# A gate by tangent in the experts' tiles instead of a sigmoid gate between two layers

## The diff under test

The ScalarE gate of the middle is removed. In each expert tile ScalarE now takes tanh(y / 2) and VectorE multiplies (tanh + 1) by y in place, before the send; the middle scales by 0.5 in the addition to `x`. Of the middle's eight products, VectorE takes groups 0, 2, 4 and 6 instead of 0 and 4. Weight loads and TensorE's reuse of the accumulator wait for the sum (`e_sum_ok`), the send waits for the gated result (`e_y_ok`).

```diff
-BY_DVE = (0, 4)
+BY_DVE = (0, 2, 4, 6)
...
-    def gate(act, g):
-        r = g % loaded
-        act.wait_ge(y_in[r], 16 * (g // loaded + 1))
-        act.activation(y[r][:], y[r][:], ACT.Silu).then_inc(s["gate_ok"], 1)
...
     def multiply(pool, g):
         r = g % loaded
-        pool.wait_ge(s["gate_ok"], g + 1)
+        pool.wait_ge(y_in[r], 16 * (g // loaded + 1))
...
-            dve.tensor_tensor(R.x[:, group(g), :], R.x[:, group(g), :], y[g % loaded][:], ALU.add
-                              ).then_inc(s["x_ok"], 1)
+            dve.scalar_tensor_tensor(out=R.x[:, group(g), :], in0=y[g % loaded][:], scalar=0.5, in1=R.x[:, group(g), :],
+                                     op0=ALU.mult, op1=ALU.add).then_inc(s["x_ok"], 1)
...
+        def e_tanh_half(act, i):
+            n = pieces(ORDER0, i)
+            act.wait_ge(s["e_sum_ok"], i + 1)
+            wait_if(act, s["e_y_ok"], i - 1)
+            act.activation(e_tanh[i % 2][:, 0:n, :], e_y_out[i % XRING][:, 0:n, :], ACT.Tanh, scale=0.5
+                           ).then_inc(s["e_tanh_ok"], 1)
...
                 if i + 1 < e_tiles:
                     e_gelu(act, i + 1)
+                e_tanh_half(act, i)
...
             dve.tensor_tensor(e_y_out[r][:, 0:n, :], got, e_b_down[i % e_ahead][:].unsqueeze(1).to_broadcast([P, n, P]), ALU.add
-                              ).then_inc(s["e_y_ok"], 1)
+                              ).then_inc(s["e_sum_ok"], 1)
+
+        def e_gate_twice(dve, i):
+            n = pieces(ORDER0, i)
+            of = e_y_out[i % XRING][:, 0:n, :]
+            dve.wait_ge(s["e_tanh_ok"], i + 1)
+            dve.scalar_tensor_tensor(out=of, in0=e_tanh[i % 2][:, 0:n, :], scalar=1.0, in1=of, op0=ALU.add, op1=ALU.mult
+                                     ).then_inc(s["e_y_ok"], 1)
...
                     if at == 0:
                         measure(dve, g)
                     else:
                         close(dve, g)
+                e_gate_twice(dve, i)
```

More of the change, by code:

```diff
@@ L137, in middle @@
     s = {n: sem("m_" + n) for n in (
-        "tables_in", "gate_ok", "pool_prod", "dve_prod", "x_ok", "stats_ok", "mv_ok", "eps_ok", "rstd_ok", "shift_ok", "xn_ok",
+        "tables_in", "pool_prod", "dve_prod", "x_ok", "stats_ok", "mv_ok", "eps_ok", "rstd_ok", "shift_ok", "xn_ok",
         "turned", "xt_ok", "gated", "steps", "mask_ok", "ranked", "placed", "owned", "cleared", "logits_ok", "sel_ok", "diff_ok", "exps", "weight_ok",
@@ L255, in scalar @@
     def scalar(act):
-        for g in range(loaded):
-            gate(act, g)
         for g in range(NG):
-            if g and g + loaded - 1 < NG:
-                gate(act, g + loaded - 1)
             normalise(act, g)
@@ L309, in multiply_here @@
         def multiply_here(g):
-            dve.wait_ge(s["gate_ok"], g + 1)
+            dve.wait_ge(y_in[g % loaded], 16 * (g // loaded + 1))
             dve.tensor_tensor(y[g % loaded][:], y[g % loaded][:], R.s[:, group(g), :], ALU.mult
@@ L468, in first_half @@
         e_y_out = [fill[1][:, 2 * r:2 * r + 2, 0:P] for r in range(XRING)]
+        e_tanh = [prob_more[:, u, 0:2 * P].rearrange("p (k d) -> p k d", d=P) for u in range(2)]
         e_ids = sb("e_ids", [P, e_tiles, 2], I32)
@@ L531, in first_half @@
             "route", "mask_ok", "ranked", "counted", "routed", "owned", "fill_zero",
-            "e_turned", "e_ids_ok", "e_x_ok", "e_up_ok", "e_pre_ok", "e_hid_ok", "e_down_ok", "e_y_ok", "fill_ok", "biased",
+            "e_turned", "e_ids_ok", "e_x_ok", "e_up_ok", "e_pre_ok", "e_hid_ok", "e_down_ok", "e_sum_ok", "e_tanh_ok", "e_y_ok", "fill_ok", "biased",
             "zeros_ok", "ones_ok", "qk_mm", "part1", "part2", "part3", "rest_ok", "v_mm", "v_ok", "scored", "max_ok",
@@ L586, in e_load_w @@
             wait_if(sp, s["e_down_ok"], i - e_ahead + 1)
-            wait_if(sp, s["e_y_ok"], i - e_ahead + 1)
+            wait_if(sp, s["e_sum_ok"], i - e_ahead + 1)
             sp.dma_start(e_w[r], D["W"][0][e, :, :]).then_inc(e_w_in[r], 16)
@@ L801, in e_down @@
             r, u = i % e_ahead, i % 2
-            wait_if(pe, s["e_y_ok"], i - 1)
+            wait_if(pe, s["e_sum_ok"], i - 1)
             pe.wait_ge(s["e_hid_ok"], 2 * (i + 1))
@@ L1023, in _ @@
             copy_ot(act, B - 1)
+            e_tanh_half(act, 0)
             for i in range(1, e_tiles):
@@ L1330, in _ @@
             e_bias(dve, 2)
+            e_gate_twice(dve, 0)
             e_result(dve, 1)
             residual(dve, B - 1)
+            e_gate_twice(dve, 1)
             for i in range(2, e_tiles):
```

## What the kernel has to compute

```python
xn = _layernorm(x)
s = _L0_attn_ref(xn, ...)          # ends in a layer norm with ln_g, ln_b
g = _silu(_L0_ffn_ref(xn, ...))    # 8 experts, top 1, gelu between W1 and W2
x = x + s * g
xn = _layernorm(x)
```

## Baseline

| what | value |
|---|---|
| median of 3 runs | 665.19 us (661.58 to 665.2) |
| profiled execution, span | 660.8 us |
| TensorE busy | 602.2 us (91%) |
| VectorE busy | 445.6 us (67%) |
| ScalarE busy | 370.7 us (56%) |
| GpSimd busy | 425.6 us (64%) |
| 326 to 346 us (experts), busy of 20 us | TensorE 19.07, VectorE 17.31, ScalarE 7.28, GpSimd 14.65 |
| 384 to 396 us (middle), busy of 12 us | TensorE 9.72, VectorE 11.68, ScalarE 10.30, GpSimd 11.15 |
| granted TensorE clock in the two | 1.00 and 0.50 of full |

### One profiled run, no edit

One profiled execution on the slowest core, in us unless ns is written; L12 is line 12 of the kernel. 1 busy time (PEld: TensorE's weight loads), 2 busy tenths in 40 slices (PEclk: granted clock), 3 DMA queues, 4 the chain that ended last, 5 costly groups with the idle time before them and its releaser, 6 DMA issues.

```text
span 660.8 us, 15192 instructions
## 1 busy us (share of the span) xinstructions
PE 602.2 (91%) x4762; PEld 496.5 (75%) x4762; DVE 445.6 (67%) x1839; ACT 370.7 (56%) x905; POOL 425.6 (64%) x484
## 2 busy tenths in 40 slices
PE   7987999999999999999999269788999799999996
PEld 4765677777777777689888258777999699999972
DVE  6489877888877778637887394956777244434458
ACT  6654788888888878763334275523555533333322
POOL 8365568868888888826776492467777146666620
PEclk9967999999999999999999755999999799999999
DMA  8534645445554455537778410062111258888357
GB/s 262 160 98 150 203 144 162 149 145 172 166 157 150 156 159 161 184 93 219 235 236 246 144 48 1 1 210 85 55 60 54 72 159 236 263 251 261 100 174 228
DMA packets 67998, 102.57 MB, mean 155 GB/s; under 512 B 9328, under 2 KB 45680, under 8 KB 67920
## 3 DMA queue, kind: packets, MB, share of 16 engines
q1 hardware_dynamic: 58016, 76.81, 39.8%
q0 software_dynamic: 7168, 16.40, 7.0%
q10 hardware_dynamic: 2736, 8.41, 3.2%
HBM read 68.40 MB, written 33.18 MB: 154 GB/s over the span
## 4 chain that ended last, share of the span: by engine, by line
PE 69%; DVE 16%; DMA 5%; issue 3%; POOL 3%; ACT 3%; SPq 0%; DVEq 0%; ACTq 0%; POOLq 0%
PE a_p_s L1655 7%; PE a_p_s L1678 4%; PE a_p_s L704 4%; DMA a_stacks<-parts 4%; PE a_p_o L732 4%; PE a_p_t L717 4%; PE a_p_t L719 3%; PE a_p_t L718 3%; PE a_p_t L1718 3%; PE a_p_misc L1667 2%; PE a_p_qk L1667 2%; PE a_p_t L1655 2%; PE a_p_s L795 2%; PE a_p_o L736 2%; PE a_p_t L810 2%
## 5 line engine op out<-in xcount | busy, mean ns | idle before, releaser
L1054 DVE CUSTOM_DVE_ANT_0 a_high<-a_p_s,f_shared 128x256 f32<-128x256 f32 x168 | 70.5, 420 | 31.5 <-PE a_p_s L705 31.1
L1575 POOL DMA_INDIRECT tok<-a_e_ws,a_stacks x64 | 61.9, 968 | 45.8 <-DVE a_e_ws L1899 33.0
L1350 POOL TENSOR_TENSOR a_high<-a_high,a_top 128x768 f32<-128x768 f32 x42 | 61.8, 1470 | 34.3 <-DVE a_top L1054 34.0
L962 ACT ACTIVATE a_prob_more<-a_p_t 128x384 f32<-128x384 f32 x128 | 63.1, 495 | 30.4 <-PE a_p_t L719 28.7
L704 PE MATMUL a_p_s<-a_stacks 72*128 72x256 bf16 x256 | 72.4, 284 | 8.4 <-DVE a_top L1054 6.2
L1568 POOL DMA_INDIRECT slots<-k_xn,k_pos x64 | 64.9, 1014 | 22.4 <-issue 18.6
L1891 DVE TENSOR_TENSOR a_e_ws<-a_p_s,a_e_ws 128x512 f32<-128x512 f32 (+1 forms) x39 | 25.1, 644 | 65.2 <-ACT a_e_ws L1797 65.2
L1393 POOL DMA_INDIRECT tok<-a_fill,a_e_ids x39 | 38.9, 998 | 30.0 <-DVE a_fill L1281 18.9
L705 PE MATMUL a_p_s<-a_stacks 72*128 72x128 bf16 x256 | 57.0, 223 | 0.0
L1655 PE MATMUL a_p_s<-a_fill,a_stacks 128*128 128x256 f32 (+1 forms) x236 | 54.5, 368 | 0.0
L1350 POOL TENSOR_TENSOR f_cos_sin<-f_cos_sin,a_top 128x768 f32<-128x768 f32 x22 | 32.3, 1469 | 29.7 <-DVE a_top L1054 29.5
(11 more groups left out here) (335 smaller groups left out, 1841.7 us busy)
## 6 DMA issues: line engine op xcount, KB each, us to landing
a_stacks<-parts SPq DMA_DIRECT2D x64, 288.0 KB
a_stacks<-in_W SPq DMA_DIRECT2D x39, 384.0 KB, 3.9
a_e_ws<-in_W SPq DMA_DIRECT2D x23, 514.0 KB
slots<-a_fill ACTq DMA_DIRECT2D x19, 432.0 KB, 2.5
parts<-a_part SPq DMA_DIRECT2D x32, 192.0 KB, 2.5
a_stacks<-slots SPq DMA_DIRECT2D x29, 144.0 KB, 3.2
a_fill<-slots SPq DMA_DIRECT2D x19, 144.0 KB, 2.4
k_x<-in_x SPq DMA_DIRECT2D x8, 256.0 KB, 4.5
```

Source lines behind the costliest of these rows:

```text
L962: act.activation(prob[m % 2][x], p_t[n % 2][:, 0:S + P], ACT.Exp, scale=-1.0).then_inc(s["prob_ok"], 1)
L1054: dve.tensor_tensor_reduce(out=out[:, x, :], in0=p_s[n % banks][:, cols], in1=bias_q[:, h, at], scale=-1.0, scalar=3.0e38, op0=ALU.add, op ...
L1350: pool.tensor_tensor(arg[:, 0:subtracted, :], arg[:, 0:subtracted, :], top[r][:, t, 0:subtracted].unsqueeze(2).to_broadcast([P, subtracted ...
L1575: pool.indirect_dma_start(D["tok1"], bass.IndirectOffsetOnAxis(ap=x_in[r][:, k, P:P + 1].bitcast(I32), axis=0), y_out[r][:, k, :], None).t ...
```

## Timing with the edit

Change in run time: +1.8%.

The changed kernel takes 672.06 us (median of 4 runs, 671.33 to 677.97) against 663.67 us for the kernel before (4 runs, one more than the table ahead of the prediction has, 661.58 to 665.2). The ratio is 1.0179 with a 95% interval of 1.0125 to 1.0234: slower by 11.9 us as the ratio has it (0.0179 x 663.67), by 8.4 us as the two medians have it. The profiled executions, 660.8 and 669.6 us, differ by 8.8 us.

A forecast was written before the change was run, and what follows sets the result against it. The prediction took the loop through GpSimd's power to bound the experts' stage and GpSimd the middle. 15 + 1 - 3 = 13 us on 665.2, taken as 11, gave 676 us, range 667 to 683.

The forecast's parts named there:

- The loop through GpSimd: Experts' stage: GpSimd's power queues behind the previous tile's sends and VectorE waits for it, a loop of 4.65 us plus VectorE's work.
- the ring: Experts' stage before the change: result, sends, power and VectorE's work, one turn per two tiles, already setting the spacing near 7 us.
- Its size: Experts' stage: each turn gains 2.05 us from statistics and two products, counted as 1.9 us for eight turns, 15 us.
- The middle: Middle: GpSimd, busy without a gap, sets the pace; two products moved to VectorE and the removed gate gain 3.1 us.
- The gate's part: Middle, first group: it no longer waits for a gate on ScalarE, 0.62 us.
- The products: Middle, groups 2 and 6: handing GpSimd's products of 1.27 us each to VectorE takes 2.5 us off the pace.
- No reloading of tables: ScalarE: no reloading of its tables expected between the two functions; no time counted for it.
- The drain: After the experts' stage: the last tiles' sends come about 1 us later.
- The step from 13 to 11: Whole sum: 13 us lowered to 11, as TensorE, not the loop, is the limit in some turns.
- The strongest way to the other side: VectorE's waits absorb the products, late sends harmless: experts cost 1 us, middle gains 3, 663 us; no separate chance given.

## Review

### Why the prediction was right in its direction and near in size

It said 676 us, slower, with a range of 667 to 683. Measured were 672.06 us, which is 8.4 us above the kernel before by the medians and 11.9 us by the ratio; it had said 11.

The main cause of the slowdown is an order on GpSimd. In every second expert tile VectorE closes a layer norm of `s`, and for that it needs the power -0.5 of the variance, an operation of 1.0 us that stands in GpSimd's program behind the sends of the tile before. The change made each send wait for the layer norm's statistics, the tangent and the new product, and so the power came later too: VectorE stood still for it 10.7 us in all instead of 3.7, and the experts' stage took 92.9 us instead of 79.1. With nothing altered in the changed kernel but that the power stands ahead of the sends, the stage took 84.6 us. The prediction rested on four steps.

**The loop through GpSimd.** The step said that the experts' stage is paced not by TensorE, busy 95% of it, but by a ring: a tile's result, its sends, the power, the close, the next result. In the changed kernel this held. The send starts 2.26 us after the result instead of 0.75, and VectorE waits up to 2.1 us for the power. With all of the added work kept but the send freed from the product the stage took 83.0 us, 10.0 less, and the kernel 665.2 us, 1.0042 of the kernel before where the changed kernel has 1.0179. With the power moved ahead of the sends, and all the work as in the changed kernel, the stage was 8.3 us shorter and the kernel took 665.1 us (1.0051), although this move has a price of its own, 2.9 us of stage in the kernel before. So 8 to 10 of the 13.8 us come from the power queued behind later sends. The added work itself costs about 3 us: 3.2 between the kernel with the freed send (83.0 us of stage) and the same kernel without tangents and products (79.8), and 2.6 between the changed kernel and the kernel before when both have the power ahead of the sends (84.6 and 82.0).

That the ring "already sets" the pace of the kernel before is shown for some turns only. There VectorE waited for the power at five of eight closes, and a turn between two such closes took 7.37 us. Moving the power ahead of the sends took these waits away and gained nothing: the stage grew to 82.0 us, and the ratio was 1.0043 (0.9994 to 1.0091).

**Its size.** The step gave 1.9 us for each of eight turns, 15 us. Measured were 1.68 us a turn (8.68 against 7.00) over the seven turns between eight closes, 11.8 us, and 13.8 in the whole stage. A turn that the ring sets in both kernels grew by 1.6 us, from 7.37 to 8.98, where 2.05 had been added up. Its statistics and product took 0.86, 0.38 and 0.39 us, as forecast, but VectorE starts an instruction a little before the recorded end of the last one, and from the result's end to the product's end it was 1.50 us; the other product of the turn, of a half tile, added 0.20 instead of 0.41. A turn with one send instead of two in the ring had slack and grew by 0.99, from 6.60 to 7.59 us.

Something that was not in the sum made the stage longer: TensorE, which had the full clock through the whole stage before, now idles in it, and the granted clock falls for a time. Ten microseconds of the changed kernel, and in them a result for which VectorE waited; then the same result in the kernel before:

```profile
320.00:330.00 10.00, 6.92 (x45) 6.74 (x46) 8.45 (x31) 4.86 (x12) 5.57 (x8) 0.83 0.63 198
```

```profile
325.35 0.42 DVE L1282 TENSOR_TENSOR a_fill<-a_p_t,a_e_b_down 128x256 f32<-128x256 f32 x1 [1.50 <-PE a_p_t L802]
```

```profile
322.00 0.42 DVE L1281 TENSOR_TENSOR a_fill<-a_p_t,a_e_b_down 128x256 f32<-128x256 f32 x1 [0.31 <-PE a_p_t L810]
```

TensorE is busy 6.9 of 10 us there and the clock is 0.83; VectorE waited 1.50 us for a product of TensorE, where the same result of the kernel before waited 0.31. The turn with this wait took 8.34 us. The other turn of its kind took 7.59 us, though the clock fell to 0.83 in it too, and one at the full clock took 7.70 in the changed kernel with two of the middle's products given back to GpSimd, whose experts' stage is the same code. So the lower clock accounts for some 0.7 us in the one turn and for nothing visible in the other, an estimate. Over the whole stage its share was not separated; with the send freed the clock was 1.00 throughout.

**The middle.** This step failed. It said that GpSimd is busy without a gap and sets the pace, so that handing over two products of 1.27 us gains 2.5 us, and 0.62 us more for the first gate. The middle became 1.4 us shorter. The gate's part was right: the first addition to `x` comes 0.73 us after the first possible start instead of 1.39. The products brought 0.75 us: from the addition of group 0 to that of group 7 it is 18.24 us instead of 18.99, and with two of the four products given back to GpSimd 18.98. GpSimd had hardly a gap in the kernel before, but VectorE was busy too, 11.68 of the 12 us from 384 to 396 against GpSimd's 11.15. The timeline of the changed kernel from the addition to `x` of group 4 to that of group 5, whose product GpSimd keeps:

```profile
399.20 0.69 DVE L310 SCALAR_TENSOR_TENSOR k_x<-a_low,k_x 128x512 f32<-128x512 f32 x1
...
399.30 1.46 POOL L277 TENSOR_TENSOR k_rstd<-k_var_eps,k_neg_half 128x4 f32<-128x4 f32 x1
...
400.73 1.26 POOL L270 TENSOR_TENSOR a_low<-a_low,k_s 128x512 f32<-128x512 f32 x1
...
400.84 0.38 DVE L317 BATCH_NORM_AGGREGATE k_mean_var<-a_x_stats 128x2 f32<-128x6 f32 x4
...
401.13 0.89 DVE L321 SCALAR_TENSOR_TENSOR a_x_shift<-k_mean_var,k_rstd 128x4 f32<-128x4 f32 x1
...
402.03 0.69 DVE L310 SCALAR_TENSOR_TENSOR k_x<-a_low,k_x 128x512 f32<-128x512 f32 x1
```

The product that GpSimd keeps still starts only behind the power of the group before (at 400.73), so the spacing into such a group stays at 2.83 us; and a spacing into a group whose product VectorE took is 2.62 us, VectorE's own work. Only the spacings into groups 2 and 6 changed, by 0.54 and 0.21 us. A work item taken from a busy engine is worth at most what the next limit leaves, and here that was VectorE, 0.2 us below. The two engines also shut each other out: VectorE's shift of 128x4 took 0.89 us while GpSimd's product ran, and ended with it, against 0.15 otherwise.

**No reloading of tables.** This held: ScalarE did not load its function tables anew between the two functions. In the experts' stage the trace has one table load, of 1.28 us, ahead of the first gelu and none between gelu and tangent in 23 tiles. The Trainium skill, page "ScalarE: Activation LUTs", section "Table sets: the hidden batching unit", says that functions in one set share a load, while a change to another set needs a load of its own. The trace agrees with a shared set: a load at each switch would have shown here as 1.28 us before each tangent, and the trace shows none.

The drain, from the last result to the first work of the middle, was to grow by 1 us and grew by 0.6. The forecast's sum before rounding, 15 + 1 - 3 = 13 us, is also what the stages say, 13.8 + 0.6 - 1.4 = 13.0, but that is luck: the experts' stage was put 1.2 us too high, the drain 0.4 and the middle's gain 1.6, and these cancel. The step from 13 to 11, because TensorE would be the limit in some turns, was not tested.

The strongest way to the other side was that VectorE's waits for the power take up the new products and the late sends hold nobody up, for 663 us. It did not come: VectorE's waits for the power grew by 7.0 us. Even the changed kernel with the power ahead of the sends was not faster than the kernel before (1.0051).

### What to carry to other kernels

When an in-order engine serves two streams, the sends of one tile and a small operation that another engine waits for, ask what a later condition on the first does to the second: here VectorE stood still up to 2.1 us a turn for an operation of 1.0 us that had nothing to do with the tangent. Place new work after looking at what waits for it: the product was put behind the statistics, and the send waited for both. (A product ahead of the statistics was not tried.) And price work taken off a busy engine by the next limit behind it, not by its duration: 2.5 us of GpSimd's products in the middle bought 0.75.

### What the runs showed of the hardware that I had not expected

- A GpSimd product with two SBUF inputs and a VectorE instruction with two shut each other out. A VectorE product of 0.66 us took 1.74 us when it began 0.07 us after GpSimd's of 1.25 us, and a small shift of 0.15 us took 0.89. The other way round, GpSimd's product took 1.61 us instead of 1.26 when it began 0.2 us after a VectorE addition of 0.69. The statistics, with one input, took 0.87 us beside them as elsewhere.
- The same program's executions spread by nearly 2%: the kernel before had 657.8 to 669.4 us in 31 runs. Of the difference between the two profiles compared here, 2.7 us lie in one stretch of the same code, 20 us long, in which the granted clock was 0.74 in the one and 0.91 in the other.
- Moving the power ahead of the sends, which took every wait for it away, made the kernel before no faster (ratio 1.0043, 0.9994 to 1.0091).
